# A transformer block on eight cores: token-major attention values, engine orders planned ahead, three score places

### What does this kernel compute?

```python
x = x + attn_a(layernorm(x), ...)   # causal softmax attention, 16 heads of 64
x = x + ffn(layernorm(x), ...)      # an attention without a mask, see below
x = x + attn_b(layernorm(x), ...)   # retention scan, layer norm, gate
x = x + ffn(layernorm(x), ...)
...
def _L0_ffn_ref(hidden_states, ...):
    pooled = hidden_states.mean(axis=1)
    ...                             # top 2 of 8 experts and their gates, per batch element
    q = _svd_moe(hidden_states, qWm, qU, qS, qV, qb, top_idx, gates) * SCALE
    k = _svd_moe(...); v = _svd_moe(...)      # dense projection plus gated rank-16 terms
    attn = softmax(einsum('bhsd,bhtd->bhst', q, k))
    ctx = einsum('bhst,bhtd->bhsd', attn, v)
    return _svd_moe(ctx, oWm, oU, oS, oV, ob, top_idx, gates)
...
def _L0_attn_b_ref(x, Wq, Wv, Wg, Wo, beta, ln_gamma, ln_beta):
    state = scan(lam * previous + v)          # along the tokens
    y = layernorm(q * state) * ln_gamma + ln_beta
    return (y * silu(x @ Wg.T)) @ Wo.T
```

### What does the change do?

The program is written anew around the same layers. A tile is now 256 keys by 256 queries of both heads, still 128x1024 exponentials; the causal layer has 288 such tiles and each expert layer 512, 1312 in all (1344 before). The exponentials become the weights of the value matmuls and the values, 64 columns with a column of ones beside them, the moving side: the output is token-major, with the denominator in its 65th column. The end of a unit (a head pair and 256 queries, 192 in all) is a small reciprocal, one multiplication and two transposes. Queries are kept in the arena where the context will stand. The order of every engine is made beforehand by a list scheduler with estimated durations. Expert layers have three score places (six banks), one bank for values and one for all other groups. The rank-16 term of the expert values becomes a ninth matmul of each value group. Scalar work around the softmax shift and the norm's root moves from ScalarE to GpSimd.

```diff
-                        mm(PVB[cl][0:64, s:CH], va[:, 0:64], r[:, s:CH],
-                           start=(c.tk == 0), stop=lastk, tile_position=(0, 0))
-                        ins = mm(PVB[cl][64:128, s:CH], va[:, 64:128], r[:, CH + s:2 * CH],
-                                 start=(c.tk == 0), stop=lastk, tile_position=(0, 64))
...
-                                ins = mm(DENB[q0:q0 + 32, s:CH], ONES[:, 0:32],
-                                         r[:, hd * CH + s:(hd + 1) * CH],
-                                         start=(c.tk == 0), stop=lastk, tile_position=(0, q0))
...
+                    for kb in range(2):
+                        for qb in range(2):
+                            if c["diag"] and kb > qb:
+                                continue
+                            for h in range(2):
+                                w = r[:, h * 512 + kb * 256 + qb * 128:h * 512 + kb * 256 + qb * 128 + 128]
+                                g0 = (2 * qb + h) * 65
+                                ins = mm(o[:, g0:g0 + 65], w, vhead(2 * c["m"] + kb, 2 * p + h),
+                                         start=False,
+                                         stop=c["last"] and kb == 1 and qb == 1 and h == 1)
...
-                    v_.tensor_copy(PVF[0], PVB[0])
-                    v_.tensor_copy(PVF[1], PVB[1])
-                    v_.tensor_copy(DN, DENB).then_inc(vGE, 1)
...
-                    chain(v_.reciprocal(DN, DN))
-                    join()
-                    for cl in range(2):
-                        for q in range(4):
-                            q0 = 64 * cl + 32 * (q // 2)
-                            ins = v_.tensor_copy(RB[cl][32 * q:32 * q + 32, :], DN[q0:q0 + 32, :])
...
+                    acc = pvb(u)[:, 0:260].rearrange("p (g n) -> p g n", g=4)
+                    rc = RC[:, 4 * (u % 2):4 * (u % 2) + 4]
+                    chain(v_.reciprocal(rc, acc[:, :, DH]))
+                    join()
+                    if u >= 2:
+                        v.wait_ge(tF, n[("C", "", u - 2)])
+                    v_.tensor_tensor(CTOK[u % 2].rearrange("p (g n) -> p g n", g=4), acc[:, :, 0:DH],
+                                     rc.unsqueeze(2).broadcast_to([128, 4, DH]), ALU.mult).then_inc(vU, 1)
...
+                    for kb in range(2):
+                        ks = KT[:, p * 2048 + (2 * c["m"] + kb) * 128:p * 2048 + (2 * c["m"] + kb + 1) * 128]
+                        for h in range(2):
+                            ins = mm(pd[:, h * 512 + kb * 256:h * 512 + kb * 256 + 256],
+                                     ks[64 * h:64 * h + 64, :], q[64 * h:64 * h + 64, :],
+                                     start=True, stop=True, tile_position=(64 * h, 0))
...
-    PSD = [nc.alloc_psum_tensor(f"psd{i}", [128, 1024], F32) for i in range(2)]
-    PSX = [nc.alloc_psum_tensor(f"psx{i}", [128, 512], F32) for i in range(4)]
+    PSD = [nc.alloc_psum_tensor(f"psd{i}", [128, 1024], F32) for i in range(3)]
+    PSX = [nc.alloc_psum_tensor(f"psx{i}", [128, 512], F32) for i in range(2)]
...
+SLOTS = {"a": 2, "f1": 3, "f2": 3}
+PVBANKS = (6,)
+FBANKS = {"a": (7, 4, 5), "f1": (7,), "f2": (7,)}
...
+C_MM = 0.217
+C_SWITCH = 0.1
+C_S = 0.24
+C_PV = 0.32
+C_OPEN = 0.12
...
+            for e in free:
+                if free[e]:
+                    r = pick(e)
...
+                if mode == "s" or two or full <= 1 or tiles[si]["last"]:
...
+            if pi < si and ("S", pi) in done:
...
+                cand = (g.prio, 1 if g.bank is None else 0)
```

More of the change, by code:

```diff
@@ L22 @@
 NRING = 6
+VW = 66
 FFN = ("f1", "f2")
[L26 to L51, removed]
+PREV = {"a": "x", "f1": "a", "b": "f1", "f2": "b"}
@@ L54, with __init__ @@
+class Group:
+    def __init__(self, key, n, each, prio, pre, step, hold):
+        self.key, self.n, self.each, self.prio = key, n, each, prio
+        self.pre = set(pre)
+        self.step = step
+        self.hold = hold
+        self.at = 0
+        self.bank = None
 class Plan:
     def __init__(self):
[L59 to L88, removed]
-            else:
-                keep.append((due, k, a))
-        self.later = keep
@@ L191, in do, with job @@
[L191 to L195, removed]
+        self.jobs, self.groups = {}, {}
+        self.tiles, self.units = [], []
+        self.order = {e: [] for e in ("PE", "ACT", "DVE", "POOL", "SP")}
+        self.user = {}
+        self.slot = {}
+        self.done_at = {}
+        self.spans = []
+    def job(self, key, eng, dur, prio, pre=(), nbytes=0):
+        assert key not in self.jobs, key
+        j = Job(key, eng, dur, prio, [x for x in pre if x is not None])
+        j.nbytes = nbytes
+        self.jobs[key] = j
@@ new lines, in group, with run, enlist, finish @@
+    def group(self, key, n, prio, pre, eng, dur, epre=(), each=C_MM, step=2, hold=()):
+        g = Group(key, n, each, prio, [x for x in pre if x is not None], step,
+                  [x for x in hold if x is not None])
+        self.groups[key] = g
+        self.job(ev(*key), eng, dur, prio - 1000, [key] + list(epre))
+    def run(self):
+        jobs, groups, tiles = self.jobs, self.groups, self.tiles
+        done = set()
+        waiting = {}
+        left = {}
+        ready = {e: [] for e in ("PE", "ACT", "DVE", "POOL", "SP")}
+        known = set(jobs) | set(groups)
+        for i, t in enumerate(tiles):
+            known |= {("S", i), ("PV", i)}
+        def enlist(x):
+            n = 0
+            for k in x.pre:
+                assert k in known, (x.key, k)
+                waiting.setdefault(k, []).append(x)
+                n += 1
+            left[x.key] = n
+            if n == 0:
+                (ready[x.eng] if isinstance(x, Job) else ready["PE"]).append(x)
+        for x in list(jobs.values()) + list(groups.values()):
+            enlist(x)
+        now = 0.0
+        events = []
+        free = {e: True for e in ready}
+        dma_free = 0.0
+        bank_busy = {b: None for b in range(8)}
+        si = pi = 0
+        nS, nP = len(tiles), len(tiles)
+        exp_done = [("E", i) for i in range(nS)]
+        att = False
+        mode = "f"
+        open_groups = []
+        def finish(key):
+            done.add(key)
+            self.done_at[key] = now
+            for x in waiting.get(key, ()):
+                left[x.key] -= 1
+                if left[x.key] == 0:
+                    (ready[x.eng] if isinstance(x, Job) else ready["PE"]).append(x)
+            if key[0] == "e" and key[1:] in groups:
+                b = groups[key[1:]].bank
+                bank_busy[b] = None
+        slot = self.slot
+        for L in ("a", "f1", "f2"):
+            for j, i in enumerate([i for i in range(nS) if tiles[i]["L"] == L]):
+                slot[i] = j % SLOTS[L]
+        def done_layer():
+            return si > 0 and tiles[si]["L"] != tiles[si - 1]["L"]
+        def tile_ok(i):
+            t = tiles[i]
+            return all(k in done for k in t["spre"])
+        def slot_free(i):
+            ns = SLOTS[tiles[i]["L"]]
+            if i >= ns and ("E", i - ns) not in done:
+                return False
+            s = slot[i]
+            return bank_busy[2 * s] is None and bank_busy[2 * s + 1] is None
+        def pick_pe():
+            nonlocal si, pi, att, mode, now
+            if si < nS and not att and tile_ok(si):
+                t = tiles[si]
+                if si == 0 or tiles[si - 1]["L"] == t["L"] or ("E", si - 1) in done:
+                    att = True
+            if att and si < nS and tile_ok(si) and slot_free(si):
+                full = sum(1 for j in range(max(0, si - 3), si) if ("E", j) not in done)
+                two = si + 1 < nS and tile_ok(si + 1) and slot_free(si + 1)
+                if mode == "s" or two or full <= 1 or tiles[si]["last"]:
+                    d = C_S + (C_SWITCH if mode != "s" else 0)
+                    mode = "s"
+                    s = slot[si]
+                    self.order["PE"].append(("S", si, [self.user.get(2 * s), self.user.get(2 * s + 1)]))
+                    self.user[2 * s] = self.user[2 * s + 1] = ("E", si)
+                    k = ("S", si)
+                    si += 1
+                    return d, [k]
+            if pi < si and ("S", pi) in done:
+                t = tiles[pi]
+                if all(k in done for k in t["ppre"]):
+                    d = C_PV + (C_SWITCH if mode == "s" else 0) + (C_OPEN if t["first"] else 0)
+                    mode = "f"
+                    self.order["PE"].append(("PV", pi))
+                    k = ("PV", pi)
+                    pi += 1
+                    return d, [k]
+            best = None
+            for g in ready["PE"]:
+                if isinstance(g, Job):
+                    cand = (g.prio, 0)
+                else:
+                    if g.bank is None:
+                        if not any(bank_busy[b] is None for b in usable(g)):
+                            continue
```

(211 more changed lines are left out.)

1908 lines of the change are left out of this document (945 added, 963 removed).

### What does the profiler show before the change?

The page is one execution under the profiler, slowest core; times in us unless marked ns, Lnnn a source line. Parts: engine busy times, 40 slices in busy tenths (PEclk is TensorE's granted clock), DMA queues, the critical chain, the costliest instruction groups (busy, mean ns, idle before and its releaser), DMA issues.

```text
span 3336.3 us, 39243 instructions; the slowest of 8 cores (3320.5 to 3336.3 us)
## 1 busy us (share of the span) xinstructions
PE 2322.1 (70%) x13448; PEld 725.8 (22%) x13448; DVE 1314.8 (39%) x1994; ACT 1512.1 (45%) x1726; POOL 396.6 (12%) x423
## 2 busy tenths in 40 slices
PE   3655677767587767767766679775877676766676
PEld 1211211112232111111111234332311111111112
DVE  3344433235643242333323447666423323233232
ACT  0232246654105656666765322110066565766752
POOL 0232122211001101100001210000011010000022
PEclk9887888989888988888889889887988897899988
DMA  4100030002510000001101461114100000101013
GB/s 103 38 13 13 26 63 13 14 7 76 167 62 28 13 21 19 13 16 39 57 1 45 90 150 39 44 45 157 48 26 20 20 13 20 29 23 54 1 57 127
DMA packets 48528, 151.08 MB, mean 45 GB/s; under 512 B 6608, under 2 KB 6736, under 8 KB 48080
## 3 DMA queue, kind: packets, MB, share of 16 engines
q1 hardware_dynamic: 36000, 125.49, 11.0%
q0 software_dynamic: 12336, 23.07, 4.6%
HBM read 138.06 MB, written 33.55 MB: 51 GB/s over the span
## 4 chain that ended last, share of the span: by engine, by line
PE 46%; DVE 26%; issue 12%; ACT 9%; DMA 4%; POOL 2%; DVEq 1%; ACTq 0%; SPq 0%; POOLq 0%
ACT MISC L953 8%; PE psx L894 6%; PE psd L876 6%; PE psx L807 6%; DVE MISC L1146 5%; DVE MISC L1141 5%; PE psx L811 4%; PE psx L907 4%; PE psx L829 3%; PE psd L802 3%; PE psx L837 3%; PE psx L802 3%; PE psd L837 2%; DVE STT L1164 2%; PE psx L815 2%
## 5 line engine op out<-in xcount | busy, mean ns | idle before, releaser
L953 ACT ACTIVATE MISC<-psd,NEGC 128x1024 bf16<-128x1024 f32 (+3 forms) x1344 | 1375.0, 1083 | 875.7 <-PE psd L878 874.0
L876 PE MATMUL psd<-MISC,KT 64*128 64x512 bf16 (+3 forms) x1344 | 464.6, 396 | 120.2 <-ACT MISC L953 114.4
L894 PE MATMUL psx<-MISC,VT 128*64 128x512 bf16 (+3 forms) x1344 | 446.7, 412 | 38.5 <-POOL MISC L1305 20.5
L878 PE MATMUL psd<-MISC,KT 64*128 64x512 bf16 (+3 forms) x1344 | 470.0, 400 | 0.0
L896 PE MATMUL psx<-MISC,VT 128*64 128x512 bf16 (+3 forms) x1344 | 448.3, 413 | 0.0
L807 PE MATMUL psx<-XB,MISC 128*128 128x512 bf16 x480 | 157.8, 413 | 138.9 <-DVE MISC L1092 122.9
L811 PE MATMUL psx<-XB,MISC 128*128 128x512 bf16 x480 | 167.1, 415 | 95.8 <-DVE MISC L1061 76.5
L1299 POOL TENSOR_TENSOR MISC<-MISC 128x512 bf16<-128x512 bf16 x96 | 99.7, 1038 | 1083.0 <-DVE MISC L1061 864.9
L907 PE MATMUL psx<-MISC,ONESs 128*32 128x512 bf16 (+3 forms) x2688 | 225.6, 399 | 0.0
L1299 POOL TENSOR_TENSOR MISC<-KT 128x512 bf16<-128x512 bf16 x96 | 99.6, 1038 | 1009.6 <-DVE KT L1054 846.8
L876 PEld LDWEIGHTS psd<-MISC,KT 64*128 64x128 bf16 x1344 | 102.5, 94 | 459.2 <-issue 450.8
(11 more groups left out here) (176 smaller groups left out, 2710.7 us busy)
## 6 DMA issues: line engine op xcount, KB each, us to landing
Xs<-XA SPq DMA_DIRECT2D x32, 512.0 KB, 2.9
MISC<-fWq SPq DMA_DIRECT2D x32, 512.0 KB, 3.5
XB<-Xs SPq DMA_DIRECT2D x32, 512.0 KB, 4.0
XB<-xin SPq DMA_DIRECT2D x16, 512.0 KB, 3.4
XA<-xin SPq DMA_DIRECT2D x16, 512.0 KB, 4.0
MISC<-fWk SPq DMA_DIRECT2D x16, 512.0 KB, 3.4
MISC<-fWo SPq DMA_DIRECT2D x16, 512.0 KB, 3.4
Xs<-XB SPq DMA_DIRECT2D x16, 512.0 KB, 2.9
```

The costliest lines, as they stand in the source:

```text
L876: mm(pd[:, s:CH], ks[0:64, :], q[0:64, cl * CH + s:(cl + 1) * CH], start=True, stop=True, tile_position=(0, 0))
L878: mm(pd[:, CH + s:2 * CH], ks[64:128, :], q[64:128, cl * CH + s:(cl + 1) * CH], start=True, stop=True, tile_position=(64, 0)).then_inc(sSC, 1)
L894: mm(PVB[cl][0:64, s:CH], va[:, 0:64], r[:, s:CH], start=(c.tk == 0), stop=lastk, tile_position=(0, 0))
L953: s_.activation(r, pd, AF.Exp, bias=NEGC[:, col:col + 1], scale=sc).then_inc(aEX, 1)
```

### How long did it take before?

| what | value |
|---|---|
| TensorE matmul busy | 2322.1 us, 70% of the span |
| ScalarE busy | 1512.1 us, 45% |
| VectorE busy | 1314.8 us, 39% |
| GpSimd busy | 396.6 us, 12% |
| chain that ended last | PE 46%, DVE 26%, issue 12%, ACT 9%, DMA 4% |
| mean granted TensorE clock | 0.879 of full speed |
| 920 to 1300 us (f1: projections, first attention half) | ACT busy 176.8 of 380, clock 0.90 |
| 1300 to 1700 us (f1: mostly second attention half) | PE busy 281.4, ACT busy 258.6 of 400, clock 0.87 |
| 2860 to 3240 us (f2: second attention half) | PE busy 259.9, ACT busy 248.9 of 380, clock 0.90 |

### What was predicted before the run?

The prediction took attention to bound the kernel, with ScalarE idling behind score matmuls and TensorE the closer limit after the change. 1840 us for 1312 tiles plus 690 us outside gave 2530 us, range 2340 to 2780.

### What happened to the run time?

Faster: a run takes 29.6% less time than it did.

The kernel after takes 2350.70 and 2351.59 us; the ratio to before is 0.704, 95% interval 0.7025 to 0.7055, so about 988 us are gone.

A forecast was written before the change was run, and what follows sets the result against it.

The forecast's parts named there:

- The two terms of the sum: Whole kernel: 1312 attention tiles at 1.4 us take 1840 us; 690 us for what lies outside, somewhat less than before.
- The head-pair end holds the attention up: Old attention: 48 reciprocals (161.0 us) and 384 copies (161.1 us) on VectorE precede evictions TensorE needs; it stops 4.98 us.
- The floor of the exponentials: Attention on ScalarE: the 1312 exponentials need at least 1.42 ms.
- TensorE becomes the closer limit: Attention tiles: eight short value matmuls each, with scores, projections and switches, make TensorE the closer limit at 1.4 us a tile.
- The price of the short value matmuls: Attention on TensorE: eight short value matmuls, each with its own 128x128 weights, cost 0.25 to 0.9 us a tile.
- The feared case: Value matmuls not overlapping weight loads, 242 ns each: about 2.2 us a tile, kernel near 3580 us; slower overall had chance 0.04.
- A third score place lets ScalarE run ahead: Attention: a third score place was to let ScalarE run ahead; no separate size given.
- A misfit order hardly costs 800 us: Planned order: one misfitting real durations, with one bank for all other groups, stalls too, but hardly for 800 us.

### Why was the prediction right, and where it was off?

The forecast was 2530 us, 2340 to 2780; the kernel takes 2351, only 11 us above the lower end. The direction and most of the mechanism hold. The two terms of the sum do not stand for what the forecast named, the third score place is no reason for the gain, and one remark about risk was plainly wrong.

**The main cause.** TensorE is kept fed far better. It has nearly the same work (2041 us at full clock before, 1932 after), but idles 319 us in place of 1014 and has a mean granted clock of 0.952 in place of 0.879. Runs show two things that this needs. First, the end of a head pair no longer stops the engines: in the old kernel, with that end cut to two copies, the time falls from 3340 to 2908 us, 432 us. Second, the projections for the next head pair stand between the tiles where ScalarE's real pace leaves room: the new kernel's own instructions, ordered from an exponential of 0.4 us in place of 1.05, take 3201 to 3220 us in place of 2351. Nearly all of the 557 us from 2908 to 2351 lie in the attentions. That shows when the expert layers' values are projected before the attention and the outputs after it: the new kernel still takes 2346 to 2352 us, the three attentions 1522 us against 2061 in the old kernel with the short end, and the stretch between the two expert attentions, with the retention layer, 536 us against 518. So the lighter retention layer does not explain them. How they divide between the order and the shape of the tiles was not isolated: the new tiles were not run in the old order, nor the old tiles in the new one. What is shown is that without a fitting order nearly all of the gain is gone.

**"The head-pair end holds the attention up" was right.** The forecast had TensorE wait at the end of each head pair for evictions behind a reciprocal of 128x512 and eight copies on VectorE. Leaving out that chain alone gives 3000 us, 340 less. In the old kernel's timeline the eviction that TensorE waits for (L1061) comes only behind the whole chain:

```profile
1519.94 3.35 DVE L1141 RECIPROCAL MISC<-MISC 128x512 f32<-128x512 f32 x1
...
1523.40 3.44 DVE L1146 COPY MISC<-MISC 32x512 f32<-32x512 f32 x8
...
1526.94 1.29 DVE L1154 TENSOR_TENSOR XA<-MISC 128x512 bf16<-128x512 f32 x2
1528.15 0.74 DVE L1061 TENSOR_SCALAR MISC<-psx,CST 128x512 bf16<-128x512 f32 x1
1529.04 1.01 PE L811 MATMUL psx<-XB,MISC 128*128 128x512 bf16 x2 [4.98 <-DVE MISC L1061]
```

The Trainium skill, "TensorE: Matmul & The Clock Gate", section "Architectural detail: the array is 16× 32×32, not 1× 128×128", says that VectorE's queue is strictly first in, first out. The trace before agrees: TensorE stopped for 4.98 us behind an eviction that itself took 0.74 us, and the eviction started only when the chain was through.

**The floor of the exponentials was read too high.** The forecast multiplied 1312 exponentials by their mean duration of 1.083 us to "at least 1.42 ms". Exponentials in a row overlap a little: in the old kernel 1344 of them kept ScalarE busy for 1375.0 us, 1.02 us apiece, which gives 1342 us for 1312. Measured are 1332.6.

**"TensorE becomes the closer limit" was right with the projections, not for the tile alone.** In the f1 attention TensorE is busy for 557.7 of 644 us and ScalarE for 517.9. With the values and output projections of the expert layers taken out of the attention, TensorE is busy for 434.8 of 517 us and ScalarE for 515.4, 1.01 us a tile, so there ScalarE is the limit. The whole took 2346 to 2352 us, as before: the time only moved to other stages.

**The price of the short value matmuls was within the bounds.** The forecast gave 0.25 to 0.9 us for eight. Measured are 501.9/10368 = 0.048 us apiece, 0.38 us for eight; in a tight stretch at full clock 8 take 0.41 us and 16 take 0.67, so 0.033 more for each. The feared case, weight loads that do not overlap and 242 ns for each matmul, did not come. (Its sum was also too low: eight at 242 ns are 1.94 of its 2.2 us a tile, which leaves 0.26 for all else, where the scores alone take 0.35.) The same page of the Trainium skill, section "Step-by-step: what each phase is for", says that TensorE can pull weight loads ahead of matmuls in flight. The trace agrees: a load has a mean of 98 ns, three times that spacing.

**The two terms of the sum were too large, and the split between them is partly luck.** For the attention stood 1312 tiles at 1.40 us, 1840 us; measured are 1.36 us a tile, 1783 us. Yet the 1.40 were meant as TensorE's work, and TensorE is busy for only 1.19 us a tile there (1566 of 1783 us). The rest is waiting, for which the forecast had no term: in the two expert attentions ScalarE waits 243 us for the softmax shift. For all other stages stood 690 us, taken from no row; measured are 566. That second term carries 124 of the 179 us by which the forecast missed. It came out lower because the order moves half of the value projection and part of the output projection in between the tiles: with both kept outside, the other stages take 826 us, nearly the 862 of the kernel before, the attentions 1522 us, 1.16 us a tile, and the whole the same time.

**"A third score place lets ScalarE run ahead" failed as a reason for the gain.** Two places with three banks for the other groups take 2235 us, 116 less than the kernel as it stands. ScalarE's wait for score matmuls is 125 us with three places, 128 with two places and three banks, and 136 with two places and one bank, so the place hardly lets it run ahead. What ScalarE waits for is the softmax shift, 416.5 us in the kernel as it stands and 295.0 with two places and three banks: that difference of 121 us is about the whole 116. With two places and one bank the kernel takes 2470 us, so beside a single bank the third place does pay 120 us; ScalarE's wait for the shift is 501.1 us then. Why the place shortens that wait stays open.

**"A misfit order hardly costs 800 us" was wrong.** With one duration misjudged, the exponential at 0.4 us in place of 1.05, it cost 850.

### What carries over to other kernels?

Where an in-order engine ends a work unit with a long chain, look at what stands behind the chain on that engine: cutting it was worth 432 us here, nearly half of the gain, although VectorE was busy for only 39% of the span. An order fixed ahead is as good as the durations that it is planned from; measure the one that paces the loop, since a wrong one cost 850 us with the same instructions. And count score places and free banks together: the same two banks were worth 116 us more as room for the other groups than as a third place. Look first at what ScalarE waits for; here it was no longer the scores.

### What did the runs show of the hardware that was not expected?

Taking 1856 matmuls away from the old kernel without its chain took 89 us from TensorE's busy time on core 4 (2283.6 to 2194.8 us), while its granted clock fell from 0.919 to 0.905. At full clock that is 2099 - 1986 = 113 us of work, and the span fell by about 50 us. So part of the work removed from an engine that waits came back as a lower clock; why the clock fell was not tested. Over all the runs, spans from 2234 to 3336 us, busy time times clock stays between 1930 and 2100 us, so between these kernels most of the difference is idle time and clock, not work.
